# A bias product of 3 rows is widened to 128 rows

**Profiler page.** One profiled execution on the slowest core, in us unless ns is written; L12 is line 12 of the kernel. 1 busy time (PEld: TensorE's weight loads), 2 busy tenths in 40 slices (PEclk: granted clock), 3 DMA queues, 4 the chain that ended last, 5 costly groups with the idle time before them and its releaser, 6 DMA issues.

```text
span 178.0 us, 4405 instructions
## 1 busy us (share of the span) xinstructions
PE 166.4 (94%) x1189; PEld 151.6 (85%) x1189; DVE 138.6 (78%) x614; ACT 108.0 (61%) x292; POOL 106.9 (60%) x234
## 2 busy tenths in 40 slices
PE   7989799999999999999999999999999999988291
PEld 7777689889999999999998989898989898968191
DVE  3656867989797979797979797988989788775722
ACT  3154483768594949494949394958676775482231
POOL 5143337585676767676767777776767657555421
PEclk9999999999999999999999999999999999999968
DMA  4629443001030302020111214120204020201111
GB/s 124 192 65 313 135 74 47 12 20 46 2 92 0 79 10 63 25 61 28 41 48 36 52 30 58 30 59 20 69 0 88 0 79 0 74 22 55 31 29 29
DMA packets 11937, 9.96 MB, mean 56 GB/s; under 512 B 1123, under 2 KB 10902, under 8 KB 11926
## 3 DMA queue, kind: packets, MB, share of 16 engines
q1 hardware_dynamic: 11456, 9.54, 20.8%
q10 hardware_dynamic: 438, 0.28, 0.5%
q0 software_dynamic: 32, 0.01, 0.1%
HBM read 7.69 MB, written 2.13 MB: 55 GB/s over the span
## 4 chain that ended last, share of the span: by engine, by line
PE 78%; DVE 6%; DMA 5%; POOL 5%; issue 2%; SPq 1%; ACT 1%; DVEq 0%; POOLq 0%
PE bank L766 14%; PE bank L799 14%; PE bank L755 7%; PE bank L846 5%; PE bank L836 4%; PE bank L785 4%; PE bank L920 4%; PE bank L877 4%; PE bank L760 4%; PE bank L883 4%; PE bank L851 3%; DMA x_all<-in_x 3%; PE bank L789 3%; PE bank L907 2%; DMA gm_rows<-mod_rows_dram 2%; PE bank L706 2%
## 5 line engine op out<-in xcount | busy, mean ns | idle before, releaser
L766 PE MATMUL bank<-w,hid 128*128 128x128 f32 x256 | 33.3, 275 | 0.0
L799 PE MATMUL bank<-x1T,w 128*128 128x256 f32 x128 | 32.8, 380 | 0.0
L292 ACT ACTIVATE hT<-bank,modT 128x256 f32<-128x256 f32 x16 | 9.0, 564 | 36.2 <-PE bank L755 36.1
L766 PEld LDWEIGHTS bank<-w,hid 128*128 128x128 f32 x256 | 30.9, 192 | 0.0
L799 PEld LDWEIGHTS bank<-x1T,w 128*128 128x128 f32 x128 | 23.0, 190 | 2.6 <-ACT x1T L296 0.2
L377 POOL TENSOR_TENSOR rstd_n<-vare_n,power 128x2 f32<-128x2 f32 x32 | 22.6, 706 | 2.5
L375 POOL TENSOR_TENSOR vare_n<-mv_n,eps 128x2 f32<-128x2 f32 x32 | 6.3, 198 | 24.4 <-DVE mv_n L447 24.4
L305 ACT ACTIVATE keepT<-bank,modT 128x255 f32<-128x255 f32 x32 | 16.2, 560 | 0.0
L453 DVE TENSOR_SCALAR ny<-bank,mv_ny,rstd_ny 128x128 f32<-128x128 f32 x32 | 11.7, 406 | 5.6 <-POOL rstd_ny L377 5.6
L438 DVE BATCH_NORM_STATS2 stats_z<-bank 128x6 f32<-128x128 f32 x32 | 7.9, 290 | 9.1 <-PE bank L766 9.0
L422 POOL TENSOR_TENSOR out_sb<-x,prod 128x256 f32<-128x256 f32 (+1 forms) x16 | 11.3, 709 | 5.9 <-DVE prod L559 3.1
(11 more groups left out here) (126 smaller groups left out, 467.8 us busy)
## 6 DMA issues: line engine op xcount, KB each, us to landing
gm_rows<-mod_rows_dram SPq DMA_DIRECT2D x16, 192.0 KB, 3.2
out<-out_sb SPq DMA_DIRECT2D x15, 128.0 KB, 1.9
bv_row<-bv_rows_dram SPq DMA_DIRECT2D x16, 64.0 KB, 3.2
w<-in_w SPq DMA_DIRECT2D x1, 512.0 KB, 5.4
x_all<-in_x SPq DMA_DIRECT2D x1, 384.0 KB, 5.9
kqvo<-in_kqvo SPq DMA_DIRECT2D x2, 128.0 KB, 2.6
wmod<-in_wmod SPq DMA_DIRECT2D x1, 256.0 KB, 6.0
mix_w<-in_mix_w ACTq DMA_DIRECT2D x1, 192.0 KB, 4.9
```

The source lines that it names most:

```text
L766: last = nc.tensor.matmul(banks[6][:, c * D:(c + 1) * D], hid[:, f, c * 128:(c + 1) * 128], w2[:, f, :], start=False, stop=(f == FF - 1 an ...
L799: return nc.tensor.matmul(bank[:, f % 2 * L:(f % 2 + 1) * L], w1[:, f * 128:(f + 1) * 128], x1T[:, :], start=True, stop=True)
```

**Starting point.**

- median of 3 runs: 181.24 us (179.32 to 183.94)
- span of the profiled execution: 178.0 us
- PE busy: 166.4 us (94%)
- DVE busy: 138.6 us (78%)
- ACT busy: 108.0 us (61%)
- POOL busy: 106.9 us (60%)
- mean granted TensorE clock: 0.985
- PE, DVE, ACT, POOL busy from 50 to 60 us: 10.00, 8.91, 7.12, 7.46 us
- chain that ended last: PE 78%, DVE 6%, DMA 5%, POOL 5%

**Computes.**

```python
h = _layernorm(x) * (1 + ca) + sa
# _L0_attn_ref
Q = (x @ Wq + bq); K = (x @ Wk + bk); V = (x @ Wv + bv)
Q = elu(Q) + 1; K = elu(K) + 1
KV = einsum('nshd,nshm->nhmd', K, V)
...
x = layer_norm(x + out @ Wo + bo, g1, beta1)
y = relu(x @ W1 + b1) @ W2 + b2
return layer_norm(x + y, g2, beta2)
```

**Patch.**

`ones3` and `bias_parts` get 128 partitions in place of 3. Both are zeroed whole on VectorE at the start; the first three partitions of `ones3` are then set to one, and the bias parts are written into the first three of `bias_parts`. The product contracts over 128 rows, of which 125 are zero on both sides. PE waits once for the new memset.

```diff
-        ones3 = sb("ones3", [3, 128], BF16)
+        ones3 = sb("ones3", [128, 128], BF16)
...
-        bias_parts = sb("bias_parts", [3, D], BF16)
+        bias_parts = sb("bias_parts", [128, D], BF16)
...
-            nc.vector.memset(ones3[:, :], 1.0).then_inc(const_dve, 1)
+            nc.vector.memset(ones3[:, :], 0.0).then_inc(const_dve, 1)
             nc.vector.memset(eps[:, :], EPS_LN).then_inc(const_dve, 1)
             nc.vector.memset(power[:, :], -0.5).then_inc(const_dve, 1)
+            nc.vector.memset(bias_parts[:, :], 0.0).then_inc(const_dve, 1)
+            dve.wait_ge(const_dve, 6)
+            nc.vector.memset(ones3[0:3, :], 1.0).then_inc(const_dve, 1)
...
-                dest = bias_parts if i else rest
-                nc.vector.scalar_tensor_tensor(dest[:, :], high[i][:, :], part_mask[:, i:i + 1], source[:, :], ALU.mult,
+                dest = bias_parts[0:3, :] if i else rest[:, :]
+                nc.vector.scalar_tensor_tensor(dest, high[i][:, :], part_mask[:, i:i + 1], source[:, :], ALU.mult,
...
                         pe.wait_ge(parts, 6)
+                        pe.wait_ge(const_dve, 7)
...
-                    nc.tensor.matmul(chunked(banks[4]), ones3[:, :], bias_parts[:, :].unsqueeze(1).broadcast_to([3, NC, D]),
+                    nc.tensor.matmul(chunked(banks[4]), ones3[:, :], bias_parts[:, :].unsqueeze(1).broadcast_to([128, NC, D]),
                                      start=True, stop=False)
```

**After the run.** The edit saved 2.5% of the run time.

With the bias product over 128 rows the kernel takes 175.41 us (median of 4 runs, 174.86 to 176.5) against 180.78 us for the kernel before in the same comparison (4 runs, 179.32 to 183.94). The ratio, taken over runs of the chip's faster state alone, is 0.9749, 95% interval 0.9704 to 0.9795. The two medians stand 5.4 us apart, the one of before with the run of 183.94 us in it. The profiled execution took 175.55 us; its span is 173.8 us against 178.0.

A forecast was written before the change was run, and what follows sets the result against it. PE was taken to set the pace in the loop. Likeliest 0.24 us a step over 16 steps is 3.8 us, less 0.4 for first steps and chains through DVE: from 181 to 177.8 us, range 175.4 to 181.0.

The forecast's parts named there:

- the type: Rival for the loop's gaps: they belong to the change between bf16 and f32; time stays at 181 us; no own chance.
- 0.11 us lost ahead of the product: Loop, four parts of L836 before K's bias product: 0.11 us lost a step; hT lets only 0.12, rather 0.06, return.
- 0.10 in it: K's bias product in the loop: takes 0.21 us to its successor for 256 bf16 columns worth 0.11.
- 0.12 behind it: Loop, four parts of L846 behind the bias product: take 0.55 us, for 0.43.
- the lower end: Low end of the saving forecast for a loop step: 0.17 us, in a range to 0.33, likeliest 0.24.
- an exposed load: Bias product's own weight load in the loop: may be exposed once the product starts earlier, for 0.09 us a step.

**Why the prediction was right.**

**The cause.** The bias product of K was the only matmul with 3 rows among matmuls with 128. Around it TensorE could not load weights ahead of the running matmul: the load of the narrow product began only with the product, and that of the next wide one too. With 128 rows the loads run ahead again, and a loop step (one pass of PE's list of products) went from 9.27 to 9.01 us. In the profiled executions this made the new kernel 3.50 us earlier behind the last bias product, of the 4.2 us between the two spans; the measured times were 180.78 and 175.41 us, ratio 0.9749.

**It is the rows, not the type.** That the held-back loads belong to the rows and not to the types had been read from one trace. It was then shown: the same product over 64 rows kept a step of 9.27 us, over 97 rows it took 9.01 us, and over 3 rows in f32, with no change of type, the losses remained (a step of 9.68 us, of which 0.32 are the added columns and 0.09 the longer f32 load). Two narrow products in a row cost 0.11 us a step more than one, the time of their columns, so the price is paid once on the way in and once on the way out; the load of the second one started 0.11 us ahead of its matmul, so few rows alone don't hold a load back. The edge lies above 64 and at or below 97 rows; no size between them was tried, so whether it goes by groups of 32 rows is open.

The Trainium skill, page "TensorE: Matmul & The Clock Gate", section "Step-by-step: what each phase is for", says that a weight load is pulled ahead of running matmuls when the row groups don't conflict, or when it goes to the background weight buffer. The traces agree that loads are pulled ahead: between products of the same 128 rows, and between two of the same 3 rows, they started 0.11 us ahead. Equal rows do conflict, so of the two conditions only the second can explain these; no run here shows which buffer a load used. Between 3 or 64 rows and 128 the loads were held back. The runs show that the change of rows does this, and not why.

**The size.** Forecast were 0.17 to 0.33 us a step, likeliest 0.24, from 0.11 us lost ahead of the product, 0.10 in it and 0.12 behind it. These terms don't give the lower end: with the first cut to 0.06 and 0.09 taken off for an exposed load they add up to 0.19. Measured were 0.25 as a mean of ten steps: 0.06 ahead, 0.09 in it and 0.10 behind. That the first term would be cut to about half, since the product needs hT (the transposed input of K, written by ScalarE), came true: in the loop after the change hT ends at 91.65 and the product starts at 91.70. In the step at 21 us, where hT had long been there, the part ahead of the product went from 0.60 to 0.50.

**A step that missed.** The forecast allowed 0.09 us for an exposed load of the product once it waits for hT. Next to nothing of it shows: load and matmul stand at 91.69 and 91.70, and the successor follows at 91.81. As a mean of ten steps it follows by 0.12 us, of which 0.11 is the time of the columns.

**A term that was absent.** The forecast of 177.8 us lay 2.4 us above the measured median, and 175.41 us is the very edge of the range of 175.4 to 181.0; within 2% had been given 0.48 and faster 0.47. The steps gave what was forecast: 3.4 us were expected of them, 3.50 had come behind the last bias product. The ratio is worth 0.0251 x 180.78 = 4.5 us, about 1 us more. In the profiled executions that much hangs on the clock in the tail, of which the forecast had no term: before, the granted clock fell to 0.67 from 168 to 172 us; after the change it stayed at 1.00 to 172 us, and the same products took 2.04 us in place of 2.94. PE's longest wait ahead of these products was about the same in both, 2.47 us before and 2.77 after. That the change keeps the clock up isn't shown, and two slower kernels speak against it: in the profiled executions with the product of 3 rows made twice, and with it in f32, the clock was at 1.00 to the last product as well. In a later comparison, that of the kernels with 64 and 97 rows, six of seven runs of the kernel before had a mean clock of 0.990 or 0.991, and the one at 0.999 was the fastest, 178.85 us; of four runs of the changed kernel three had 0.999 or 1.000 and one 0.990, the slowest, 176.5 us. So the clock is worth about a microsecond in either kernel, and that part of the gain was luck as far as the forecast goes. The rest is the scatter of the kernel before, whose median was 181.24 us where the forecast began, 180.78 in the comparison and 179.76 in the later one, where 97 rows, with the same steps as 128, took 175.92 us, 3.8 us less: close to what the steps give.

**The start and the rest of the engines.** The added memsets cost nothing that shows: the first Q product starts at 8.83 us before and 8.90 after. The first bias product did start 0.26 us later (8.34 against 8.08), but with 97 rows and the same memsets it started at 8.09. DVE was not a limit: in the loop it is busy 9.03 us of ten from 50 to 60 us, up from 8.91, and PE stays full at 10.00.

**What to carry to other kernels.**

On a TensorE that is busy throughout, look at the starts of neighbours, not at the busy time: a lone matmul with few rows showed 0.28 us busy both ways and cost 0.25 us more than a full one. Padding it with zero rows, here to 97 or 128 beside neighbours of 128, costs a memset outside the loop and no streaming time. Where that can't be done, put narrow products of the same rows next to each other, so that the price is paid once. And check which input the matmul waits for, since that bounds what the cure can return.

**What the runs showed of the hardware.**

- A load of 128 columns of weights in bf16 takes 90 ns with 3 rows and 96 ns with 128. The Trainium skill, page "TensorE: Matmul & The Clock Gate", section "LDWEIGHTS (loading the stationary operand)", says that the load time goes by columns and not by rows; these numbers agree but for 6 ns.
- A second product of 3 rows cost 0.11 us for its 256 bf16 columns, the pace of 128 rows, and its load ran 0.11 us ahead. The whole price of few rows among many is a loss of 0.11 us ahead of the product's load, that load (0.09 us in bf16, 0.18 in f32), and 0.12 us behind it, where the load of the successor waits. Where the product must wait for its input anyway, 0.25 of it came back.
- The views of the profile give a granted clock of 1.00 for a stretch ahead of the trace's first clock record (at 5.4 to 6.1 us in five kernels, at 13.6 in the one with 64 rows). Matmuls ran there at half pace, 0.21 us per 128 f32 columns in place of 0.11; the durations told it, the views didn't.
